# Loading and turning the image at the start of a conv/attention/experts kernel: rows of 3584 bytes, products in column tiles, strided copies

## The chip, the cores and the metric

One Trainium2 chip, all 8 cores; each core computes one of the 8 images of the batch, and nothing is exchanged between them. The metric is the device time of one execution, in microseconds, of the slowest core.

## The reference

x is a batch of 8 images of 56 x 56 pixels with 64 channels in float32. Cut to the parts that matter here:

```
h = groupnorm(x)                        # 32 groups of 2 channels over the 3136 pixels of an image
t = h @ W ; xn = h / |h|                # per pixel, 64 channels
x = x + relu(xn @ xn.T)**2 @ t          # 3136 x 3136 per image
t = x as 3136 tokens
t = t + conformer(layernorm(t))         # ffn, attention over 3136 tokens, conv of 31 taps, ffn
t = t + experts(layernorm(t))           # 16 experts, the best 2 per token
```

The change touches only the load of x into the core and the group norm's statistics.

## The kernel before, in words

**Layout.** The kernel works with channels on partitions: X is 128 x 1568 in float32; partitions 0 to 63 hold the 64 channels of the first half of the tokens (HALF = 1568), partitions 64 to 127 those of the second half. In memory a token's 64 channels lie together, so the image has to be turned. It is loaded into xt with 112 tokens on partitions (TOK = 112), 14 tiles of tokens per half (NHT = 14). TensorE turns tile after tile, four tiles to a PSUM bank (`ps[:, n // 4]`), ScalarE copies each bank to X, and VectorE takes the group norm's statistics from X.

**The order at the start.** The kernel is written per engine, with an order fixed by hand and semaphores between the engines. SyncE first raises 15 semaphores by constants (CREDITS, the free slots of later loops), then issues the two image transfers (load_image, one per half), then 19 loads of weights. ScalarE issues the transfer of the tables (tab, 9 matrices of 128 x 128, the identity being the first) and of wconv_sb, loads its function table, and then waits for turned banks. TensorE waits for both halves of the image (x_loaded) and for tables and wconv_sb (first_loaded), and makes 14 transposes (L297). One transpose takes 128 columns of xt (64 channels of each half) as weights and the identity as what streams through. GpSimd has nothing to do in this block but one memset.

**From the statistics on.** VectorE takes bn_stats over 4 chunks of 392 columns (CH; L365), aggregates them (L367), and a short chain of small steps follows: a product with gnmix (a table other than the identity, L302), three small VectorE steps, another product (L304), two ScalarE steps (L337, L339). Then G, the normalised image, is written (L376), its squares are summed by products (L312), clipped (L379), taken to the power -1/2 by a logarithm and an exponential on ScalarE (L233, L236), and so on to the end of the block at 33 us. The next block's first work on GpSimd is L488, on TensorE L408. Every block ends with all engines.

Of the kernel before, what the change touches and what calls it, by code (L numbers as in the profile page):

```python
# [8 lines left out]
ACT = mybir.ActivationFunctionType  # L9
# [7 lines left out]
NCORES, SIDE, C = 8, 56, 64  # L17
T = SIDE * SIDE
HALF = T // 2
NCH = 4  # L20
CH = HALF // NCH
TOK = 112
NTT = T // TOK
NHT = HALF // TOK
# [43 lines left out]
TAB = {n: i for i, n in enumerate(TABLES)}  # L68
# [8 lines left out]
def build(nc, x, tables, trig, iota, sel, params, dw, w_conv, w_f1u, w_f1d, w_f2u, w_f2d,  # L77
          wqk, wv, wo, w_pw1, w_pw2, w_gate, b_gate, w_e1, w_e2, w_e3, out):
    with ExitStack() as ctx:
        def sb(name, shape, dt=F32):  # L80
            return ctx.enter_context(nc.sbuf_tensor(name, shape, dt))

        def sem(name):
            return ctx.enter_context(nc.semaphore(name))


        tab = sb("tab", [128, len(TABLES), 128])
# [5 lines left out]
        wconv_sb = sb("wconv_sb", [128, 2, C])  # L93
# [12 lines left out]
        sel16 = sb("sel16", [128, EXPERTS // 2, 128], F16)  # L106


        xt = sb("xt", [TOK, NHT, 128])
        X = sb("X", [128, HALF])  # L110
        U = sb("U", [128, HALF])
        G = sb("G", [128, HALF])
        Z = sb("Z", [128, HALF])
# [43 lines left out]
        XM = sb("XM", [ATILE, QT * HEADS, 32], F16)  # L157
        pmx = sb("pmx", [ATILE, QT * HEADS, NQC])
        mx = sb("mx", [ATILE, QT * HEADS])
        st6 = sb("st6", [128, NCH, 6])  # L160
        gn = sb("gn", [128, 8])
        top = sb("top", [TOK, NTT, 8])
        topi = sb("topi", [TOK, NTT, 8], U32)
# [2 lines left out]
        ps = ctx.enter_context(nc.psum_tensor("ps", [128, 8, 512], F32))  # L166


        first_loaded, weights_loaded, prepared = sem("first_loaded"), sem("weights_loaded"), sem("prepared")
        shift_made, shift_applied, eps_made = sem("shift_made"), sem("shift_applied"), sem("eps_made")  # L170
        bias_ready, x_loaded, stored = sem("bias_ready"), sem("x_loaded"), sem("stored")

        def isem(name):
            return sem(name)

        x_turned, x_copied = isem("x_turned"), isem("x_copied")
        gn_stat, gn_step, gn_mean, gn_var, gn_sd, gn_done = [
            isem(n) for n in ("gn_stat", "gn_step", "gn_mean", "gn_var", "gn_sd", "gn_done")]
# [46 lines left out]
        def hcol(c):  # L225
            return slice(c * CH, (c + 1) * CH)
# [10 lines left out]

        def load_image(sp):
            for h in range(2):
                sp.dma_start(xt[:, :, 64 * h:64 * h + 64],  # L240
                             x[HALF * h:HALF * (h + 1), :].rearrange("(n p) c -> p n c", p=TOK)
                             ).then_inc(x_loaded, 16)


        with nc.Block() as block:  # L245

            first_loads = [(tab[:, :, :], tables), (wconv_sb[:, :, :], w_conv)]
            loads = [(par[:, 0:len(PARAMS)], params), (wqk_sb[:, :, :], wqk), (wv_sb[:, :], wv), (f1u[:, :, :], w_f1u),
                     (f2u[:, :, :], w_f2u), (pw1_sb[:, :, :], w_pw1), (stage[0:C], w_e1[0:C]), (stage[C:2 * C], w_e2[C:2 * C]), (stage3, sel),
                     (iota_sb[:, :], iota), (dw_sb[:, :], dw), (f1d[:, :, :], w_f1d), (f2d[:, :, :], w_f2d), (wo_sb[:, :], wo),  # L250
# [2 lines left out]

            @block.sync
            def _(sp):
                for s, n in CREDITS:
                    sp.sem_inc(s, n)
                load_image(sp)
                for dst, src in loads:
                    sp.dma_start(dst, src).then_inc(weights_loaded, 16)  # L260

            NB = (NHT + 3) // 4
# [20 lines left out]
            @block.tensor  # L283
            def _(pe):
                def supports(first, end):
                    for i, (j, p, m, h, lo) in enumerate(pieces[:end]):
                        if i >= first:
                            mm = pe.matmul(ps[p:p + m, j // TB, C * (j % TB):C * (j % TB) + C], G[:, lo:lo + m],
                                           wconv_sb[:, h, :], start=True, stop=True)
                            if i == len(pieces) - 1 or pieces[i + 1][0] // TB > j // TB:  # L290
                                mm.then_inc(t_ready, 1)


                pe.wait_ge(x_loaded, 32)
                pe.wait_ge(first_loaded, 16 * len(first_loads))
                for n in range(NHT):
                    mm = pe.transpose(ps[:, n // 4, TOK * (n % 4):TOK * (n % 4 + 1)], xt[:, n, :], tab[0:TOK, TAB["ident"], 0:TOK])  # L297
                    if n % 4 == 3 or n == NHT - 1:
                        mm.then_inc(x_turned, 1)

                pe.wait_ge(gn_step, 1)
                pe.matmul(ps[:, 4, 0:1], tb("gnmix"), gn[:, 0:1], start=True, stop=True).then_inc(gn_mean, 1)  # L302
                pe.wait_ge(gn_step, 4)
                pe.matmul(ps[:, 5, 0:1], tb("gnmix"), gn[:, 4:5], start=True, stop=True).then_inc(gn_var, 1)  # L304


                pe.wait_ge(x_copied, NB)
                pe.wait_ge(gn_done, 1)
                supports(*SUPPORTS_AT[0])
                for c in range(NCH):  # L310
                    pe.wait_ge(gsq_ready, c + 1)
                    pe.matmul(ps[:, 4 + c, 0:CH], tb("sum"), SQ[:, hcol(c)], start=True, stop=True).then_inc(nrm_ready, 1)  # L312
                supports(*SUPPORTS_AT[1])

                for u in range(2 * NCH):
                    c, h = u // 2, u % 2
                    if u == 0:
                        pe.wait_ge(gn_done, 1)
                    pe.wait_ge(xn_ready, c + 1)
                    if u >= 4 and h == 0:  # L320
                        pe.wait_ge(lo_ready, u - 2)
                    half = slice(C * h, C * (h + 1))
                    pe.matmul(ps[:, 4 + u % 4, 0:CH], tb(f"dup{h}")[half], Z[half, hcol(c)], start=True, stop=True).then_inc(dup_ready, 1)
                supports(*SUPPORTS_AT[2])

            @block.scalar
            def _(act):
                for dst, src in first_loads:
                    act.dma_start(dst, src).then_inc(first_loaded, 16)
                act.preload_act_table_set(LN_EXP)  # L330
                for k in range(NB):
                    cols, n = bank_cols(k)
                    act.wait_ge(x_turned, k + 1)
                    act.activation(X[:, cols], ps[:, k, 0:n], ACT.Copy).then_inc(x_copied, 1)
                act.wait_ge(gn_var, 1)
                act.wait_ge(eps_made, 2)
                act.activation(gn[:, 5:6], ps[:, 5, 0:1], ACT.Ln, bias=pc("eps5")).then_inc(gn_sd, 1)  # L337
                act.wait_ge(gn_sd, 1)
                act.activation(gn[:, 6:7], gn[:, 5:6], ACT.Exp, scale=-0.5).then_inc(gn_sd, 1)  # L339
                for c in range(NCH):  # L340
                    act.wait_ge(gn_done, c + 1)
                    act.activation(SQ[:, hcol(c)], G[:, hcol(c)], ACT.Square).then_inc(gsq_ready, 1)
                act_power(act, 0, lambda c: act.wait_ge(nclip_ready, c + 1), nsd_ready, ninv_ready,
                          lambda c: SQ[:, hcol(c)], RS, 0.0, -0.5, NCH)
                for u in range(2 * NCH):
                    c, h = u // 2, u % 2
                    act.wait_ge(dup_ready, u + 1)
                    act.activation(XHL[:, 0, HALF * h + CH * c:HALF * h + CH * (c + 1)], ps[:, 4 + u % 4, 0:CH], ACT.Copy).then_inc(hi_ready, 1)
                for k in range(NTB):
                    act.wait_ge(t_ready, k + 1)  # L350
                    n = min(TB, KT - TB * k)
                    full = n - (k == NTB - 1)
                    if full:
                        act.activation(T0[:, TB * k:TB * k + full, :],
                                       ps[:, k, 0:C * full].rearrange("p (j c) -> p j c", c=C), ACT.Copy).then_inc(t_copied, 1)
                    if k == NTB - 1:
                        act.activation(T0[KDUP:128, KT - 1, :], ps[KDUP:128, k, C * full:C * full + C], ACT.Copy).then_inc(t_copied, 1)

            @block.vector
            def _(dve):  # L360
                dve.memset(pc("eps5"), EPS).then_inc(eps_made, 1)
                dve.memset(pc("eps_sq"), EPS * EPS).then_inc(eps_made, 1)
                for c in range(NCH):
                    dve.wait_ge(x_copied, min(NB, ((c + 1) * CH + 4 * TOK - 1) // (4 * TOK)))
                    dve.bn_stats(st6[:, c, :], X[:, hcol(c)]).then_inc(gn_stat, 1)  # L365
                dve.wait_ge(gn_stat, NCH)
                dve.bn_aggr(gn[:, 0:2], st6[:, :, :]).then_inc(gn_step, 1)  # L367
                dve.wait_ge(gn_mean, 1)
                dve.tensor_copy(gn[:, 2:3], ps[:, 4, 0:1]).then_inc(gn_step, 1)
# [5 lines left out]
                for c in range(NCH):  # L375
                    dve.tensor_scalar(G[:, hcol(c)], X[:, hcol(c)], gn[:, 2:3], gn[:, 6:7], ALU.subtract, ALU.mult).then_inc(gn_done, 1)  # L376
                for c in range(NCH):
# [5 lines left out]
                for u in range(2 * NCH):  # L383
                    c, h = u // 2, u % 2
                    cols = slice(HALF * h + CH * c, HALF * h + CH * (c + 1))
# [725 lines left out]
        with nc.Block() as block:  # L1111
            NB = (NHT + 3) // 4
# [602 lines left out]
```

## Time and profile before

| | |
|---|---|
| three executions | 963.63, 965.31, 1032.08 us |
| median | 965.31 us |
| the profiled execution | 966.75 us |
| its span, slowest core (core 7) | 965.0 us |
| spans of the 8 cores | 956.7 to 965.0 us |
| granted TensorE clock, mean by core | 0.978 to 0.991 |

The profiled execution's time is 1.75 us above its span: what lies around the first and last instruction. Of the three executions the one at 1032.08 us is a disturbed one. The work discussed here lies in the first 14 us of the span.

### The profile page before, as it was taken

How to read it: one execution, taken by the hardware profiler on the slowest of the kernel's cores; microseconds unless marked ns; L12 is line 12 of the kernel's file. 1: busy time of each engine (PE TensorE's matmuls, PEld its weight loads, DVE VectorE, ACT ScalarE, POOL GpSimd, SP SyncE). 2: the span in 40 equal slices, each digit the busy share in tenths (PEclk: the TensorE clock that was granted, in tenths of full speed). 3: DMA queues.
4: the chain of work that ended last, by engine and by line, in shares of the span. 5: the costliest groups of instructions: out<-in, count | busy, mean ns of one | idle time of the engine just before them, and what ended most of it. 6: DMA issues, size and time to landing. Idle time of an engine off the chain costs nothing. (4 is left out here: it accounts for less than half of the span.)

```text
span 965.0 us, 19593 instructions; the slowest of 8 cores (956.7 to 965.0 us)
## 1 busy us (share of the span) xinstructions
PE 884.9 (92%) x7992; PEld 331.6 (34%) x7992; DVE 700.4 (73%) x997; ACT 647.9 (67%) x1266; POOL 147.9 (15%) x136
## 2 busy tenths in 40 slices
PE   4999999889898999999989989999898997899998
PEld 3543443334333332222222222223244443333333
DVE  3678776467799998988989879920159648877775
ACT  3655655874356768888888878899863476565654
POOL 0599100017000000000000000000100001343433
PEclk9999999999699999999999999999999999999999
DMA  8000000006100000000000000000000000000000
GB/s 209 2 1 1 2 1 1 0 1 169 33 2 2 2 2 1 1 2 1 2 2 1 2 1 1 2 2 1 2 0 1 1 1 1 5 6 6 6 6 11
DMA packets 11290, 11.92 MB, mean 12 GB/s; under 512 B 8288, under 2 KB 9120, under 8 KB 11040
## 3 DMA queue, kind: packets, MB, share of 16 engines
q1 hardware_dynamic: 10400, 8.41, 3.6%
q0 software_dynamic: 512, 1.61, 0.6%
q8 instruction: 63, 1.03, 0.4%
q10 hardware_dynamic: 288, 0.66, 0.2%
q14 instruction: 27, 0.22, 0.1%
HBM read 5.05 MB, written 0.80 MB: 6 GB/s over the span
## 5 line engine op out<-in xcount | busy, mean ns | idle before, releaser
L1060 ACT ACTIVATE PR<-ps 128x512 f32<-128x512 f32 (+2 forms) x700 | 334.3, 638 | 96.0 <-PE ps L1022 93.1
L742 DVE TENSOR_REDUCE pmx<-ps 128x2 f32<-128x896 f32 x343 | 356.3, 1087 | 47.6 <-PE ps L730 44.8
L1022 PE MATMUL ps<-QB,KB 98*32 98x512 f16 (+2 forms) x2800 | 204.1, 363 | 14.0 <-ACT QB L775 7.2
L992 PE MATMUL ps<-PR,V 128*32 128x512 f32 (+2 forms) x1400 | 167.4, 553 | 1.1 <-ACT PR L1060 1.1
L453 DVE TENSOR_TENSOR PR<-PR 128x784 f32<-128x784 f32 x100 | 97.9, 1032 | 33.7 <-ACT PR L533 33.7
L1022 PEld LDWEIGHTS ps<-QB,KB 98*32 98x32 f16 x2800 | 62.6, 95 | 159.8 <-ACT PR L1060 103.1
L533 ACT ACTIVATE PR<-ps 128x784 f32<-128x784 f32 x100 | 76.0, 827 | 53.8 <-PE ps L408 53.2
L730 PE MATMUL ps<-G,hall 64*128 64x448 f16 x560 | 93.2, 363 | 11.0 <-DVE pmx L742 10.9
L1266 ACT ACTIVATE PR<-ps 128x448 f32<-128x448 f32 x112 | 61.2, 549 | 49.1 <-PE ps L1216 48.1
L1297 DVE TENSOR_TENSOR PR<-PR,ps 128x448 f32<-128x448 f32 x112 | 69.3, 621 | 31.5 <-ACT PR L1266 31.5
L427 PE MATMUL ps<-PR,V 128*64 128x392 f32 x400 | 73.5, 501 | 1.9 <-DVE PR L453 1.9
L1576 POOL TENSOR_SCALAR X<-X,par 128x392 f32<-128x392 f32 x4 | 5.1, 1286 | 455.7 <-POOLq L965 455.7
L1216 PE MATMUL ps<-XHL,e_hi 64*128 64x448 f16 x448 | 71.2, 352 | 0.4 <-DVE V L1439 0.4
L1310 POOL TENSOR_TENSOR PR<-PR 128x448 f32<-128x448 f32 x48 | 54.5, 1136 | 98.7 <-DVE PR L1286 98.7
L730 PEld LDWEIGHTS ps<-G,hall 64*128 64x128 f16 x560 | 24.9, 93 | 114.8 <-DVE pmx L742 56.2
L1136 PE MATMUL ps<-PR,e 128*64 128x448 f32 x224 | 54.5, 564 | 5.1 <-DVE PR L1286 5.1
L408 PE MATMUL ps<-XHL 64*128 64x392 f16 x600 | 57.6, 327 | 1.0 <-PEq L245 0.9
L1216 PE MATMUL ps<-XHL,e_lo 64*128 64x448 f16 x224 | 49.3, 349 | 0.0
L1074 DVE COPY XHL<-ps 128x512 f32<-128x512 f32 (+2 forms) x7 | 4.3, 621 | 58.8 <-PE ps L992 58.8
L992 PEld LDWEIGHTS ps<-PR,V 128*32 128x32 f32 x1400 | 35.7, 111 | 28.7 <-ACT PR L1060 13.1
L573 PE MATMUL ps<-QB,tab 128*128 128x392 f32 x80 | 35.1, 520 | 4.6 <-DVE QB L609 2.6
L408 PEld LDWEIGHTS ps<-XHL 64*128 64x128 f16 x600 | 26.1, 94 | 36.4 <-issue 20.6
(222 smaller groups left out, 902.8 us busy)
## 6 DMA issues: line engine op xcount, KB each, us to landing
KB<-in_w_e SPq DMA_DIRECT2D x2, 512.0 KB, 8.6
QB<-Z SPq DMA_DIRECT2D x8, 112.0 KB, 2.6
KB<-G SPq DMA_DIRECT2D x8, 112.0 KB, 3.3
xt<-in_x SPq DMA_DIRECT2D x2, 392.0 KB, 7.0
out<-V SPq DMA_DIRECT2D x7, 112.0 KB, 2.0
QB<-Z SPq DMA_DIRECT2D x8, 84.0 KB, 2.8
KB<-G SPq DMA_DIRECT2D x8, 84.0 KB, 2.6
tab<-in_tables ACTq DMA_DIRECT2D x1, 576.0 KB, 4.3
```

The source lines that it names most:

```text
L408: mm = pe.matmul(ps[:, 2 * s + h, 0:CH], XHL[rows, key_part, key0(j):key0(j) + 128], XHL[rows, part, ds(i * CH + HALF * h, CH)], start=(t ...
L427: mm = pe.matmul(ps[64 * h:64 * h + 64, 6 + i % 2, 0:CH], T0[:, k, :], SM[:, n % NSM, CH * h:CH * (h + 1)], start=(k == 0), stop=(k == KT ...
L453: dve.tensor_tensor(SM[:, n % NSM, :], r, r, ALU.mult).then_inc(simsq_ready, 1)
L533: act.activation(RL[:, n % RELU_SLOTS, :].rearrange("p (h n) -> p h n", h=2), ps[:, 2 * s:2 * s + 2, 0:CH], ACT.Relu).then_inc(relu_ready, 1)
L730: mm = pe.matmul(ps[:, bank + e, 0:QC], q, k, start=True, stop=True)
L742: dve.tensor_reduce(pmx[:, 2 * n:2 * n + 2, kc:kc + 1], ps[:, 3 + 2 * (g % 2):5 + 2 * (g % 2), 0:QC], AX.X, ALU.max).then_inc(max_read[g % ...
L992: mm = pe.matmul(ps[32 * h:32 * h + 32, 7, 0:w], V[:, k, 32 * h:32 * h + 32], PR[:, k % PV_SLOTS, h, 0:w], start=(k == 0), stop=(k == KT - 1))
L1022: mm = pe.matmul(ps[KEY_TILE * q:KEY_TILE * (q + 1), score_bank(i, n), 0:AWIDTHS[i]], KB[0:MROW + 2, h, keys], QB[0:MROW + 2, h, chunk(i)] ...
L1060: act.activation(PR[:, j % PV_SLOTS, h, 0:AWIDTHS[i]], ps[:, score_bank(i, n), 0:AWIDTHS[i]], ACT.Exp).then_inc(exp_ready, 1)
L1216: mm = pe.matmul(ps[:, 2 * s + k, 0:QC], w[rows, e, :], XHL[rows, part, ds(i * QC, QC)], start=(n == 0), stop=(n == len(terms) - 1))
L1266: act.activation(SL[:, e % NH, :], ps[:, 2 * hidden_slot(i, e), 0:QC], ACT.Silu).then_inc(gsilu_ready, 1)
L1297: dve.tensor_tensor(HB[:, e % NH, :], SL[:, e % NH, :], ps[:, 2 * hidden_slot(i, e) + 1, 0:QC], ALU.mult).then_inc(hid_ready, 1)
```

## The change

The image is read as 112 rows per half, each row 14 consecutive tokens of 64 channels: 3584 bytes in one piece, where before each partition got 14 pieces of 256 bytes per half. A tile n now holds the tokens n, n + 14, n + 28, ... of a half. Each tile is turned by two ordinary products instead of one transpose, one per half; each uses 64 columns of the array (weights xt[:, h, n, :], 112 x 64), and writes its own 64 partitions of PSUM. ScalarE puts the turned columns at their places in X by a copy whose writes step by 14 elements (56 bytes). VectorE's statistics are taken over 14 strided groups of 112 instead of 4 chunks of 392. SyncE issues the image's two transfers ahead of the 15 credits. ScalarE issues the identity alone first, then the rest of the tables, then wconv_sb; TensorE waits for image and identity ahead of the products, and for the rest ahead of the product with gnmix.

```diff
-        xt = sb("xt", [TOK, NHT, 128])
+        xt = sb("xt", [TOK, 2, NHT, C])
         X = sb("X", [128, HALF])
+        XT = X[:, :].rearrange("c (p n) -> c n p", n=NHT)
-        st6 = sb("st6", [128, NCH, 6])
+        NSTAT = NHT
+        st6 = sb("st6", [128, NSTAT, 6])
+        ident_loaded = sem("ident_loaded")
         def load_image(sp):
             for h in range(2):
-                sp.dma_start(xt[:, :, 64 * h:64 * h + 64],
-                             x[HALF * h:HALF * (h + 1), :].rearrange("(n p) c -> p n c", p=TOK)
-                             ).then_inc(x_loaded, 16)
+                sp.dma_start(xt[:, h], x[HALF * h:HALF * (h + 1), :].rearrange("(p n) c -> p n c", p=TOK)).then_inc(x_loaded, 16)
-            first_loads = [(tab[:, :, :], tables), (wconv_sb[:, :, :], w_conv)]
+            first_loads = [(tab[:, TAB["ident"], :], tables[:, TAB["ident"], :]), (tab[:, 1:, :], tables[:, 1:, :]), (wconv_sb[:, :, :], w_conv)]
             def _(sp):
+                load_image(sp)
                 for s, n in CREDITS:
                     sp.sem_inc(s, n)
-                load_image(sp)
                 pe.wait_ge(x_loaded, 32)
-                pe.wait_ge(first_loaded, 16 * len(first_loads))
+                pe.wait_ge(ident_loaded, 16)
                 for n in range(NHT):
-                    mm = pe.transpose(ps[:, n // 4, TOK * (n % 4):TOK * (n % 4 + 1)], xt[:, n, :], tab[0:TOK, TAB["ident"], 0:TOK])
+                    for h in range(2):
+                        mm = pe.matmul(ps[C * h:C * (h + 1), n // 4, TOK * (n % 4):TOK * (n % 4 + 1)], xt[:, h, n, :], tab[0:TOK, TAB["ident"], 0:TOK], start=True, stop=True)
                     if n % 4 == 3 or n == NHT - 1:
                         mm.then_inc(x_turned, 1)
+                pe.wait_ge(first_loaded, 16 * (len(first_loads) - 1))
                 pe.wait_ge(gn_step, 1)
-                for dst, src in first_loads:
-                    act.dma_start(dst, src).then_inc(first_loaded, 16)
+                for n, (dst, src) in enumerate(first_loads):
+                    act.dma_start(dst, src).then_inc(first_loaded if n else ident_loaded, 16)
-                    act.activation(X[:, cols], ps[:, k, 0:n], ACT.Copy).then_inc(x_copied, 1)
+                    act.activation(XT[:, 4 * k:4 * k + n // TOK, :], ps[:, k, 0:n].rearrange("c (n p) -> c n p", p=TOK), ACT.Copy).then_inc(x_copied, 1)
-                for c in range(NCH):
-                    dve.wait_ge(x_copied, min(NB, ((c + 1) * CH + 4 * TOK - 1) // (4 * TOK)))
-                    dve.bn_stats(st6[:, c, :], X[:, hcol(c)]).then_inc(gn_stat, 1)
-                dve.wait_ge(gn_stat, NCH)
+                for g in range(NSTAT):
+                    dve.wait_ge(x_copied, g // 4 + 1)
+                    dve.bn_stats(st6[:, g, :], XT[:, g, :]).then_inc(gn_stat, 1)
+                dve.wait_ge(gn_stat, NSTAT)
```

## Rows read from the trace of the kernel before

**Rows 1.** The page: busy shares of the engines over the whole span.
```profile
span 965.0 us, 19593 instructions; the slowest of 8 cores (956.7 to 965.0 us)
PE 884.9 (92%) x7992; PEld 331.6 (34%) x7992; DVE 700.4 (73%) x997; ACT 647.9 (67%) x1266; POOL 147.9 (15%) x136
```

**Rows 2.** Waits in the first 14 us: engine, line, waited for: us.
```profile
PE ps L297 <- DMA xt<-in_x: 9.6, 1, 9.6
ACT X L334 <- PE ps L297: 8.1, 3, 7.7
```

**Rows 3.** Timeline, transfers as issued: start, length of issue, engine, line, names.
```profile
0.74 0.38 ACTq L329 DMA_DIRECT2D tab<-in_tables  x1
1.16 0.45 ACTq L329 DMA_DIRECT2D wconv_sb<-in_w_conv  x1
1.63 1.28 ACT L330 ACT_TABLE_LOAD   x1 [1.63 <-PEq L1705]
1.64 1.16 SPq L240 DMA_DIRECT2D xt<-in_x  x2
2.84 4.76 SPq L260 DMA_DIRECT2D par<-in_params  x1
```

**Rows 4.** DMA page of 2.0 to 4.4 us (tables alone), and landings of whole run.
```profile
DMA packets 158, 0.58 MB, mean 240 GB/s; under 512 B 7, under 2 KB 36, under 8 KB 158
...
xt<-in_x SPq DMA_DIRECT2D x2, 392.0 KB, 7.0
tab<-in_tables ACTq DMA_DIRECT2D x1, 576.0 KB, 4.3
```

**Rows 5.** Stretches: busy of five engines, PEclk (granted clock), DMA share, GB/s.
```profile
1.00:2.00 1.00, 0.00 (x0) 0.00 (x0) 0.00 (x0) 0.37 (x1) 0.00 (x0) 1.00 0.00 0
2.00:3.00 1.00, 0.00 (x0) 0.00 (x0) 0.00 (x0) 0.92 (x1) 0.00 (x0) 1.00 0.61 124
3.00:4.00 1.00, 0.00 (x0) 0.00 (x0) 0.00 (x0) 0.00 (x0) 0.00 (x0) 1.00 1.01 318
...
6.00:7.00 1.00, 0.00 (x0) 0.00 (x0) 0.00 (x0) 0.00 (x0) 0.00 (x0) 1.00 0.83 188
...
20.00:22.00 2.00, 2.00 (x5) 1.05 (x4) 1.13 (x2) 0.53 (x1) 0.00 (x0) 1.00 1.15 340
```

**Rows 6.** Timeline from the first transpose to the normalised image.
```profile
9.57 2.87 PE L297 MATMUL ps<-tab,xt 112*128 112x112 f32 x14 [9.57 <-DMA xt<-in_x]
...
12.11 0.79 ACT L334 ACTIVATE X<-ps 128x448 f32<-128x448 f32 x2 [0.20 <-PE ps L297]
...
12.69 1.04 DVE L365 BATCH_NORM_STATS2 st<-X 128x6 f32<-128x392 f32 x2 [0.18 <-ACT X L334]
...
13.76 0.26 DVE L367 BATCH_NORM_AGGREGATE gn<-st 128x2 f32<-128x24 f32 x1
...
14.08 0.59 PE L302 MATMUL ps<-gn,tab 128*128 128x1 f32 x2 [1.63 <-DVE gn L367]
```

**Rows 7.** Lines L297, L334, L365: durations in ns min/median/max, first and last start.
```profile
L297 PE MATMUL ps<-tab,xt x14: 394/394/448, 9.6 to 12.1; 112*128 112x112 f32 x14
...
L334 ACT ACTIVATE X<-ps x4: 353/546/547, 10.6 to 12.6; 128x448 f32<-128x448 f32 x3, 128x224 f32<-128x224 f32 x1
...
L365 DVE BATCH_NORM_STATS2 st<-X x4: 550/568/569, 11.2 to 13.2; 128x6 f32<-128x392 f32 x4
```

**Rows 8.** Timeline, products of 64 columns of the array (L653), later in the kernel.
```profile
182.68 1.15 PE L648 MATMUL ps<-Z,f1u 64*128 64x392 f32 x4
...
186.52 2.88 PE L653 MATMUL ps<-PR,f1d 128*64 128x392 f32 x8 [2.69 <-ACT PR L663]
187.23 0.24 PEld L653 LDWEIGHTS ps<-PR,f1d 128*64 128x64 f32 x2 [0.42 <-issue]
187.88 0.24 PEld L653 LDWEIGHTS ps<-PR,f1d 128*64 128x64 f32 x2 [0.42 <-issue]
...
191.05 1.54 PE L653 MATMUL ps<-PR,f1d 128*64 128x392 f32 x8
```

**Rows 9.** Stretches, columns as in Rows 5: the same two groups' surroundings.
```profile
186.00:189.30 3.30, 2.78 (x8) 0.77 (x8) 0.00 (x0) 2.38 (x5) 0.00 (x0) 0.50 0.00 0
189.30:192.70 3.40, 3.40 (x20) 1.55 (x20) 0.69 (x2) 2.03 (x4) 0.00 (x0) 1.00 0.00 0
```

**Rows 10.** Line L312, weight loads and products: durations in ns, first and last start.
```profile
L312 PEld LDWEIGHTS ps<-QB,tab x8: 191/335/337, 18.4 to 22.3; 128*128 128x128 f32 x8
L312 PE MATMUL ps<-QB,tab x8: 492/861/967, 18.5 to 22.6; 128*128 128x392 f32 x8
```

**Rows 11.** Timeline from the first products of L288 to the next block.
```profile
17.04 1.79 ACT L342 ACTIVATE QB<-G 128x392 f32<-128x392 f32 x4 [0.55 <-DVE G L376]
...
17.15 1.51 PE L288 MATMUL ps<-wconv_sb,G 128*128 128x64 f32 x6 [1.20 <-DVE G L376]
...
24.37 0.94 ACT L236 ACTIVATE QB<-QB 128x392 f32<-128x392 f32 x2
...
33.88 0.17 POOL L488 MEMSET shift<- 64x96 f32 x1 [32.99 <-POOLq L245]
```

**Rows 12.** Lines on tile gw: L1448 reads every eighth element, L1467 adjacent ones.
```profile
L1467 DVE TENSOR_TENSOR V<-V,gw x4: 218/384/550, 809.9 to 827.3; 112x64 f32<-112x64 f32 x2, 112x384 f32<-112x384 f32 x2
L1448 DVE TENSOR_TENSOR gw<-top x2: 165/183/201, 808.0 to 817.3; 112x4 f32<-112x4 f32 x1, 112x24 f32<-112x24 f32 x1
```

More of the change, by code:

```diff
@@ L239, in load_image @@
             for h in range(2):
-                sp.dma_start(xt[:, :, 64 * h:64 * h + 64],
-                             x[HALF * h:HALF * (h + 1), :].rearrange("(n p) c -> p n c", p=TOK)
-                             ).then_inc(x_loaded, 16)
+                sp.dma_start(xt[:, h], x[HALF * h:HALF * (h + 1), :].rearrange("(p n) c -> p n c", p=TOK)).then_inc(x_loaded, 16)
         with nc.Block() as block:
-            first_loads = [(tab[:, :, :], tables), (wconv_sb[:, :, :], w_conv)]
+            first_loads = [(tab[:, TAB["ident"], :], tables[:, TAB["ident"], :]), (tab[:, 1:, :], tables[:, 1:, :]), (wconv_sb[:, :, :], w_conv)]
+            assert TAB["ident"] == 0
             loads = [(par[:, 0:len(PARAMS)], params), (wqk_sb[:, :, :], wqk), (wv_sb[:, :], wv), (f1u[:, :, :], w_f1u),
```

## The prediction

> **What bounds the kernel now.** Over the span TensorE is busy 92% [rows 1], but that mean says nothing of the stretch in question. I read the waits of the first 14 us next: TensorE does nothing until 9.57 us, when the image's transfer has landed, and ScalarE waits for TensorE [rows 2]. From there the timeline shows one chain with no slack: 14 transposes, the last copy, the last statistics, the aggregate at 13.76, the product with gnmix at 14.08 [rows 6]. Everything to the end of the block at 33 us hangs on it, and the next block starts after all engines [rows 11]. So what is won or lost up to the end of the aggregate (14.02 us) should come through to the end nearly one to one. The stretch is 1.5% of the span; 2%, about what a measurement of this kernel can tell from no change, is 19 us. Nothing here can reach that.
>
> **The landing of the image.** SyncE's first image issue is at 1.64; ScalarE's first is at 0.74, when both engines are past the start [rows 3]. The difference is the 15 credits, 0.9 us. After the change the image is issued at 0.74 and 1.15. The credits come behind; their readers are loops in the next block, so they cost nothing. The first bytes of the tables move after 2 us [rows 5], 1.3 us after their issue; the image's can do the same. ScalarE's third transfer moves its table load from 1.63 to some 2.05, hidden until the first copy at over 8 us.
> Rate: large pieces moved at 124 GB/s in the first of the stretches, then 318, and 340 later [rows 5]; the tables alone had a mean of 240 [rows 4]. The 256-byte pieces of the image went at 188 at the DMA engines' busy share of 0.83 [rows 5]. That is what the longer pieces improve.
> Ahead of the last image byte lie the image (0.80 MB) and the identity (0.065), and, as they are issued at the same moment as the second half, perhaps the rest of the tables (0.52 MB). Image and identity alone: 0.12 MB by 3.0, the other 0.75 MB at 318 GB/s is 2.35 us, so 5.35; with 0.3 us for the landing 5.7. With the tables' rest: (1.39 - 0.12) / 0.318 = 4.0, so 7.0 and 7.3. At the mean rate of 240 from 2.2 on with all of it: 8.3. The queues look even to me, so near the second: TensorE starts at 7.1, 2.5 us earlier; the ends are 5.7 and 8.3.
> The Trainium skill, "DMA: Bandwidth & Descriptors", section on queues, rings and completion order, speaks against the split: an SDMA engine takes turns between the queues that have work, so the tables' rest isn't held behind the image merely because it was issued later. By that rule the start is 7.3 rather than 5.7. The trace leaves it open: with the image issued 0.9 us behind the tables, 0.58 MB of the bytes up to 4.4 us were nearly all the tables' [rows 4].
>
> **The products.** 14 transposes start 0.19 us apart, (2.87 - 0.394) / 13 [rows 6, 7]. A float32 product is two instructions: L302 is one call and shows as x2 [rows 6]. So 28 calls are 56 instructions. What one costs: eight instructions with 64 columns of the array took 2.88 us at a granted clock of 0.50 (1.2 GHz), with weight loads in pairs 0.65 us apart, and 1.54 us at 1.00 (2.4 GHz) [rows 8, 9]. So two halves of the array run side by side, and a pair costs 0.65 us for 392 columns, 1.66 ns per column; for 112 columns that is 0.187 us. Which clock holds? The column for the granted clock reads 1.00 up to 34 us, but L312 goes from 861 ns to 492 within its eight instructions, with last start 22.6 [rows 10]; the slow ones match the rate at 0.50. Until about 22 us the array therefore runs at the lower level. Sum: 28 pairs x 0.187 = 5.2 us, against 14 x 0.19 = 2.66: +2.6 us. That is the change's price. Weight loads: 64 columns took 0.24 us [rows 8], 128 took 0.335 [rows 10], so 64 more cost 0.10; if the two loads of a pair share one path, a slot is 0.20 and the sum 5.7. If the clock rises within the phase, as it did 3.6 us after L312's first start [rows 10], the last 1.6 us halve: -0.8. I take +2.6 - 0.3 = +2.3 (0.3 for cores where the rise falls inside), ends +1.8 and +3.1.
>
> **Copies and statistics.** A bank now takes TensorE 1.5 us, a copy 0.55 us [rows 7]: hidden for the first three banks. A statistic over 392 takes 568 ns [rows 7] and follows its predecessor after 0.47 [rows 6]; scaled to 112 elements, at 1.04 ns each (from 64 to 384 elements, 218 to 550 ns [rows 12]), it takes 0.28 alone and 0.18 behind another. Four to a bank are 0.8 us: hidden too. On the path is only the last bank. Before: from the last transpose's start at 12.05 to the aggregate's end 14.02, 1.97 us. After, without a penalty for the stride: product 0.39, gap 0.1, copy of 224 columns 0.35, two statistics 0.46, aggregate of 84 instead of 24 values 0.33, gaps 0.06: 1.70, so -0.27.
> Strided float32: the only narrow row is L1448, reading every eighth element: 20 more elements cost 36 ns, 1.8 ns each, against 1.04 adjacent [rows 12]; a factor of 1.7. Put on the last copy (its 224 columns beyond the fixed part are 0.19 us [rows 7]) and on two statistics of 0.12 us that is +0.13 and +0.16: the tail comes to 2.0, no change. At a factor of 4 it would be +1.0 in all, and a bank's copy 1.1 us, still hidden. I take 0, ends -0.3 and +1.0.
> The Trainium skill, "SBUF — State Buffer", note on cachelines, says that accesses which each touch a new 16-byte line pay a penalty; 56 bytes apart all do. By that rule the tail is 2.0 rather than 1.70, and the sum -0.2 rather than -0.5; the trace agrees, with its 1.8 ns against 1.04.
>
> **The wait for the rest of the tables.** It stands behind the products at 12.4; tables and wconv_sb should be there by 8.5. Nothing is queued behind it but what needs the tables. Cost 0. If it came late, gnmix would show it.
>
> **Sum.** -2.5 (landing) + 2.3 (products) + 0 (tail) = -0.2; the aggregate ends at 13.8 instead of 14.02. Against the profiled execution's 966.75 that is 966.5; that execution lies 1.4 above the median, so against the median of the runs shown 965.1. I forecast 965.1 us. Its own range goes from best ends (-3.9 + 1.8 - 0.3 = -2.4) to worst (-1.3 + 3.1 + 1.0 = +2.8).
>
> **Rivals.**
> A. The clock stays up. Products instead of transposes bring dense work from 7 to 12 us. If the clock rises there and holds until 18 us, L288 and L312 run at the full level: then ScalarE's eight steps of 0.52 bound, from 19.4 to 23.6 instead of 25.3 [rows 11]; -1.7 on top, 963.4 us. Against it: a pause of 2.69 us on TensorE, behind 1.15 us of work at 182.68, was followed by 0.50 [rows 8, 9]; here 4.7 us hold only four small products.
> B. The other side: the products don't run in pairs. If short products of the two halves, with 112 columns, wait for each other's weights, 56 x 0.187 = 10.5 us, +5.2 on the sum: 970.3 us, slower than before. It decides from a pair time of 0.20 us on (where the change is even). For it: the weight load of 0.24 us is longer than the 0.187 it has to hide behind, in [rows 8] it had 0.65. Against it: the transposes with their longer weights ran at 0.19 apart [rows 6].
> C. The image lands hardly earlier, because eight cores and the tables' rest share what memory gives (124 to 240 GB/s held): TensorE starts at 9.0; +1.9, 967.0 us, slower too.
> D. Image ahead of the tables' rest: start 5.7, -1.4: 963.7 us.
>
> **How the numbers follow.** Forecast 0.45, A 0.13, B 0.12, C 0.13, D 0.17. Executions of the unchanged kernel differ by 1.7 us (963.63 and 965.31) and the profiled one by 1.4 more. Taking in A, C and D with that, and leaving out B, the range is 962.0 to 968.0. All cases lie within 1%: same 0.985, faster over 2% 0.005, slower over 2% 0.01.
>
> **What would show it.** TensorE's first product at 7.1 (5.7: D; 9: C); 56 instructions from there in 5.2 us (10.5: B; under 4.5: the clock rose inside); tail from last product to aggregate 2.0 us; gnmix's product waiting for the aggregate, not for a transfer; L312 at 861 ns again (A: 492 from the first); L488 at about 33.7. I would be wrong altogether if something late in the span moved, such as other stretches at 0.50, which is more than this sum: the cores of one execution differ by 8 us for the same program [rows 1].

## The result, and the profile after

The changed kernel is slower: 967.8 us against 965.0 us, medians of 22 executions each; the ratio is 1.003, 95% interval 1.0022 to 1.0039, or +2.9 us (+2.1 to +3.8). That is within 2% and just inside the upper end of the forecast range (968.0), but I had forecast a gain of 0.2 us, and it is a loss clear of noise.

The start of the block, timeline of the slowest core of the changed kernel (core 4), beside [rows 6]:

```profile
8.32 5.50 PE L300 MATMUL ps<-tab,xt 112*64 112x112 f32 x56 [8.32 <-DMA xt<-in_x]
...
13.12 1.32 ACT L338 ACTIVATE X<-ps 128x448 f32<-128x448 f32 x2 [0.55 <-PE ps L300]
...
14.09 1.59 DVE L369 BATCH_NORM_STATS2 st<-X 128x6 f32<-128x112 f32 x6 [0.38 <-ACT X L338]
...
15.72 0.53 DVE L371 BATCH_NORM_AGGREGATE gn<-st 128x2 f32<-128x84 f32 x1
...
16.40 0.56 PE L306 MATMUL ps<-gn,tab 128*128 128x1 f32 x2 [2.58 <-DVE gn L371]
```

TensorE starts 1.25 us earlier than in [rows 6], works 5.50 us instead of 2.87, and the aggregate ends at 16.25 instead of 14.02. The lines behind this, with durations in ns, beside [rows 7]:

```profile
L300 PE MATMUL ps<-tab,xt x56: 394/394/449, 8.3 to 13.4; 112*64 112x112 f32 x56
...
L338 ACT ACTIVATE X<-ps x4: 574/940/942, 10.1 to 13.9; 128x448 f32<-128x448 f32 x3, 128x224 f32<-128x224 f32 x1
...
L369 DVE BATCH_NORM_STATS2 st<-X x14: 330/334/353, 11.1 to 15.4; 128x6 f32<-128x112 f32 x14
...
L371 DVE BATCH_NORM_AGGREGATE gn<-st x1: 534/534/534, 15.7 to 15.7; 128x2 f32<-128x84 f32 x1
```

A single core's landing is noisy, so the table has the mean over the eight cores of one profiled execution of each kernel, read from the same lines of each core. "Start" is the first transpose or product, "turning" from there to the start of the last one, "tail" from that to the aggregate's end, "block's end" the first instruction of GpSimd in the next block (us).

| kernel | start | turning | tail | aggregate | block's end |
|---|---|---|---|---|---|
| before | 9.40 | 2.48 | 1.97 | 13.85 | 33.59 |
| changed | 8.40 | 4.84 | 2.96 | 16.20 | 36.14 |
| difference | -1.00 | +2.36 | +0.99 | +2.35 | +2.55 |

The start is the least certain of these: the changed kernel's transfers started TensorE at 9.08 and 8.90 in two of the experiments below (e2, e3), so 1.00 us is the gain of one execution. The block's end moved by 2.55 us of the 2.9 measured. From there to the last instruction the cores need 927.1 us before and 925.9 after in the mean of these two executions; over all undisturbed executions a core's span is 962.5 us in the mean for the changed kernel and 959.8 to 960.4 for the kernel before in the four measurements beside the experiments, 2.1 to 2.7 apart, so the start of the block accounts for the loss. Block's end on core 4, beside [rows 11]:

```profile
36.25 0.17 POOL L492 MEMSET shift<- 64x96 f32 x1 [35.37 <-POOLq L246]
```

Two more views. The granted clock on core 7 of the changed kernel, columns as in [rows 5], and its products. The third line holds the gnmix chain, the fourth L316, which is L312 of before:

```profile
8.40:11.70 3.30, 3.30 (x36) 3.30 (x38) 0.53 (x3) 0.95 (x2) 0.00 (x0) 1.00 1.04 266
11.70:15.10 3.40, 1.19 (x24) 0.97 (x20) 3.02 (x13) 2.17 (x3) 0.00 (x0) 1.00 1.03 221
15.10:18.50 3.40, 1.14 (x4) 1.00 (x4) 1.35 (x6) 0.46 (x2) 0.00 (x0) 0.50 1.01 210
18.50:25.30 6.80, 6.29 (x14) 4.11 (x15) 3.24 (x7) 3.38 (x8) 0.00 (x0) 0.50 0.62 168
...
L300 PE MATMUL ps<-tab,xt x56: 259/394/447, 8.4 to 12.6; 112*64 112x112 f32 x56
```

The clock rose within the products (at 11.7 us; the last ones take 259 ns) and was back at 0.50 (1.2 GHz) before L316, whose instructions take 861 ns in the median again as in [rows 10]. (The 1.00 of the first line is again the column's reading ahead of any change of the clock, as in [rows 5]; L300's 394 ns are the lower level's.) And the transfer of the image on core 4, DMA share and GB/s in the last two columns:

```profile
2.00:3.00 1.00, 0.00 (x0) 0.00 (x0) 0.00 (x0) 0.85 (x1) 0.00 (x0) 1.00 0.70 113
3.00:4.00 1.00, 0.00 (x0) 0.00 (x0) 0.00 (x0) 0.43 (x1) 0.00 (x0) 1.00 0.99 332
4.00:5.00 1.00, 0.00 (x0) 0.00 (x0) 0.00 (x0) 0.00 (x0) 0.00 (x0) 1.00 0.88 280
5.00:6.00 1.00, 0.00 (x0) 0.00 (x0) 0.00 (x0) 0.00 (x0) 0.00 (x0) 1.00 1.12 273
6.00:7.00 1.00, 0.00 (x0) 0.00 (x0) 0.00 (x0) 0.00 (x0) 0.00 (x0) 1.00 0.91 226
```

The 318 GB/s I counted with were reached in one microsecond of these five (332); the mean of the five is 245.

### The profile page after: what moved, and what is told of

Read it like the earlier page. It is cut to its first block and busy times, and to the rows that moved or that the text cites. A ratio compares the mean times of both kernels' runs of the same rounds, so it can differ in the third digit from the quotient of the medians.

```text
span 964.2 us, 19689 instructions; the slowest of 8 cores (958.4 to 964.2 us)
## 1 busy us (share of the span) xinstructions
PE 883.8 (92%) x8034; PEld 332.1 (34%) x8034; DVE 702.3 (73%) x1007; ACT 647.5 (67%) x1266; POOL 147.9 (15%) x136
## 5 line engine op out<-in xcount | busy, mean ns | idle before, releaser
L734 PE MATMUL ps<-G,hall 64*128 64x448 f16 x560 | 92.3, 360 | 11.8 <-DVE pmx L746 11.7
```

The costliest lines, as they stand in the source:

```text
L734: mm = pe.matmul(ps[:, bank + e, 0:QC], q, k, start=True, stop=True)
```

## The experiments

Twelve kernels. Theory after the result: the rest of the tables takes every second turn from the image; the products cost what was forecast; the strided copies and the aggregate of 84 values make the tail. Diffs are against the kernel named in each.

**e1. Tables behind the image** (against the changed kernel):

```diff
 load_image(sp)
+for dst, src in first_loads[1:]:
+    sp.dma_start(dst, src).then_inc(first_loaded, 16)
-for n, (dst, src) in enumerate(first_loads):
-    act.dma_start(dst, src).then_inc(first_loaded if n else ident_loaded, 16)
+act.dma_start(*first_loads[0]).then_inc(ident_loaded, 16)
```

> The changed kernel with one thing other: the rest of the tables and wconv_sb are issued by SyncE behind the two image transfers, on the same queue, not by ScalarE beside them. Theory (the tables' pieces take every second turn of the DMA engines from the image): the first product starts near 6.5 us instead of 8.4 (mean over the cores), the aggregate ends 1.9 us earlier, and so does the block; about 0.2% faster than the changed kernel, level with the kernel before or up to 0.1% slower. Rival (memory, read by eight cores at once, sets the rate whatever is queued beside the image): first product still at 8 us or later, time as that of the changed kernel, 0.3% above the kernel before.

Measured: start 7.39, aggregate 15.12, block's end 35.09; ratio to the kernel before 1.0005 (0.9992 to 1.0019). The tables' rest beside the image costs 1.0 us (1.1 at the aggregate), little over half of what I expected: alone, the image did not land at 6.5 either, and the rival's 8 us is out too. Each start is that of one execution; with the other executions of the same transfers (9.08 and 8.90 beside, 7.18 behind) it is 1.0 to 1.9 us.

**e2. Plain copies** (against the changed kernel; X's columns then stand in another order than the rest of the kernel takes):

```diff
-act.activation(XT[:, 4 * k:4 * k + n // TOK, :], ps[:, k, 0:n].rearrange("c (n p) -> c n p", p=TOK), ACT.Copy)
+act.activation(X[:, cols], ps[:, k, 0:n], ACT.Copy)
-    dve.bn_stats(st6[:, g, :], XT[:, g, :]).then_inc(gn_stat, 1)
+    dve.bn_stats(st6[:, c, :], X[:, hcol(c)]).then_inc(gn_stat, 1)
```

> The changed kernel with the copies written one column beside the other and the statistics over 4 chunks of 392, as before the change; the tokens then stand in X in another order, so this part of the computation is changed. Theory (the stride of 56 bytes makes ScalarE's copy slow, and the aggregate of 84 values takes twice as long): a copy of 448 columns takes 0.55 us instead of 0.94, the aggregate 0.26 instead of 0.53, and the time from the last product's start to the aggregate's end 2.0 us instead of 2.8; 0.8 us, 0.1%, faster than the changed kernel. Rival (the copy is slow because TensorE writes PSUM beside it in pairs): the copy stays at 0.9 us.

Timeline of its core 7, beside the first fence above:

```profile
10.18 5.12 PE L300 MATMUL ps<-tab,xt 112*64 112x112 f32 x56 [10.18 <-DMA xt<-in_x]
...
14.96 0.79 ACT L338 ACTIVATE X<-ps 128x448 f32<-128x448 f32 x2 [0.94 <-PE ps L300]
15.54 1.04 DVE L369 BATCH_NORM_STATS2 st<-X 128x6 f32<-128x392 f32 x2 [0.92 <-ACT X L338]
16.61 0.26 DVE L371 BATCH_NORM_AGGREGATE gn<-st 128x2 f32<-128x24 f32 x1
```

Two copies in 0.79 us instead of 1.32, beside the same pairs of products; the tail is 1.81 (mean) instead of 2.96. So the stride makes the copies slow, not TensorE's writes, and strides and 14 small groups together cost 1.15 us, where I had expected 0.8. Ratio 1.0011 (1.0001 to 1.0021), with a start of 9.08 in its profile.

**e3. Transposes** (against the changed kernel; the tokens then stand in other places of X than the rest of the kernel takes):

```diff
-for h in range(2):
-    mm = pe.matmul(ps[C * h:C * (h + 1), ...], xt[:, h, n, :], ...)
+mm = pe.transpose(ps[:, ...], xflat[:, 128 * n:128 * (n + 1)], ...)
```

> The changed kernel with 14 transposes over 128 adjacent columns of the loaded rows in place of 28 products; the tokens then land in other places of X, so this part of the computation is changed. Theory (the products cost 28 pairs of 0.187 against 14 transposes of 0.19): TensorE's phase shrinks from 5.3 to 2.9 us, but the strided copies of 0.94 us then exceed the 0.75 us that a bank takes, and become the bound: some 2.2 us gained at the aggregate, not 2.6; time about that of the kernel before. Rival (products cost nothing that the copies would not cost anyway): under 1 us gained.

Its core 4, copies, statistics and aggregate:

```profile
9.62 2.86 ACT L338 ACTIVATE X<-ps 128x448 f32<-128x448 f32 x4 [6.19 <-PE ps L300]
10.60 3.60 DVE L369 BATCH_NORM_STATS2 st<-X 128x6 f32<-128x112 f32 x14 [9.70 <-ACT X L338]
14.23 0.53 DVE L371 BATCH_NORM_AGGREGATE gn<-st 128x2 f32<-128x84 f32 x1
```

Turning takes 2.48 us again, start to aggregate 6.19 instead of 7.80 (means): 1.6 gained of the 2.4, and of the 2.2 that I had expected. The bound is VectorE, not the copies as I had thought: 14 strided statistics without a pause, 0.26 us each. Start 8.90, ratio 1.0006 (0.9992 to 1.0019).

**e4. Long pieces, the old order** (against the changed kernel): credits first, all tables in one transfer, TensorE waits for image, tables and wconv_sb.

```diff
+for s, n in CREDITS:
+    sp.sem_inc(s, n)
 load_image(sp)
-for s, n in CREDITS:
-    sp.sem_inc(s, n)
-first_loads = [(tab[:, TAB["ident"], :], ...), (tab[:, 1:, :], ...), (wconv_sb[:, :, :], w_conv)]
+first_loads = [(tab[:, :, :], tables), (wconv_sb[:, :, :], w_conv)]
```

> The changed kernel with the transfers in the order of the kernel before: credits first, all tables in one transfer, TensorE waits for image, tables and wconv_sb. It holds the long pieces alone. Theory (the order gained little, the pieces something): the image is issued 0.9 us later than in the changed kernel, with the tables ahead of it; 0.59 MB of tables, then 0.80 MB of image at 240 to 320 GB/s: first product at 8.0 to 8.6, as in the changed kernel (8.4), and the time within 0.1% of it. Rival (the early issue gave the whole 1.0 us): first product at 9.4, 0.1% slower than the changed kernel.

Start 10.24, aggregate 18.08, ratio 1.0042 (1.0027 to 1.0057). My theory that the order gave little fell, and so did the rival's 9.4: with the tables ahead, the long pieces landed even later than the short ones of the kernel before.

**e5. Short pieces** (against the changed kernel):

```diff
-xt = sb("xt", [TOK, 2, NHT, C])
+xt = sb("xt", [TOK, 2, NHT, C + 16])[:, :, :, 0:C]
```

> The changed kernel with one thing other: each token's 64 channels go to a place of their own in the row (16 elements left free behind each), so that the image is cut in 256-byte pieces again. Order, products, copies as in the changed kernel. Theory (at the start, with eight cores loading, the long pieces took 200 to 230 ns each instead of 140 and so went no faster than the short ones): the first product starts at 8.4 to 8.9, as with long pieces (8.4, 9.1 and 8.9 in three profiled executions), or earlier. Rival (the long pieces gave the gain): the image's 3136 pieces of 18 ns take turns with the tables' 4096-byte ones and land at 9.5 or later, time 0.1% above that of the changed kernel.

Start 11.11, aggregate 18.77; ratio 1.0051 (1.0035 to 1.0068). The theory fell clearly, the rival holds: beside the tables' rest, long pieces land 2.0 to 2.7 us earlier (8.40, 9.08 and 8.90 in the changed kernel, e2 and e3). From 3 to 6 us on core 4, the changed kernel first, by queue (q1 is SyncE's, q10 ScalarE's; packets, MB, share of 16 engines):

```profile
q1 hardware_dynamic: 180, 0.59, 68.0%
q10 hardware_dynamic: 197, 0.30, 31.7%
```

and with short pieces:

```profile
DMA packets 578, 0.52 MB, mean 173 GB/s; under 512 B 481, under 2 KB 481, under 8 KB 578
...
q10 hardware_dynamic: 99, 0.40, 55.1%
q1 hardware_dynamic: 479, 0.12, 17.6%
```

In the same 3 us the image gets 0.12 MB instead of 0.59, in 479 packets beside the 99 of the tables' queue. On the other cores it is 0.11 to 0.20 MB instead of 0.5 to 0.6.

**e6. The order alone** (against the kernel before): the order of the change with 256-byte pieces, transposes and plain copies; its diff is the change's lines on load_image's place, first_loads, ident_loaded and TensorE's two waits.

> The kernel before with the changed order of transfers alone: image ahead of the credits, identity first, the rest of the tables behind it, TensorE waiting for image and identity only. 256-byte pieces, transposes, plain copies. Theory (order gives the whole of the earlier landing): first transpose at 8.4 to 8.9 instead of 9.4, aggregate at 12.9 to 13.3, the time 0.05 to 0.1% below the kernel before. Rival (short pieces lose against the tables' long ones when they take turns piece by piece): first transpose at 9.5 or later, time as before or above.

Start 10.89, aggregate 15.34, 1.5 us later than before; ratio 1.0011 (1.0001 to 1.0022). Core 0 from 4.5 to 6.5 us:

```profile
q10 hardware_dynamic: 84, 0.33, 71.0%
q1 hardware_dynamic: 68, 0.02, 3.7%
```

The theory fell, and the rival holds: 68 image pieces of 256 bytes go beside 84 packets of the tables' queue, 68 x 256 bytes against 0.33 MB, a twentieth. On the other cores it is 62 to 233 beside 74 to 102. In the changed kernel, with pieces of nearly one size, the two queues also came out near one for one (180 beside 197), but in e5 not (479 beside 99). So it is shown that short pieces get far fewer bytes beside long ones; that each turn is one piece is not shown. By the Trainium skill ("DMA: Bandwidth & Descriptors", queues, rings and completion order) a DMA engine takes turns between the queues that have work, a packet of some 9 to 17 descriptors at a time; that both queues move here agrees with the turns, while these counts do not settle the size of one.

**e7. Short pieces, tables behind** (against e6, edit as in e1).

> The kernel before with image and identity first and the rest of the tables and wconv_sb behind the image on SyncE's queue; 256-byte pieces, transposes, plain copies. Theory: nothing but the identity stands beside the image; 196 pieces of 18 ns per DMA engine are 3.5 us, from 1.9, at the busy share of 0.8 to 1 that they had: first transpose at 6.3 to 7.0, earlier than with the long pieces in the same place (7.4), aggregate at 11, the time 0.25 to 0.3% below the kernel before. Rival (memory sets one rate for all pieces): first transpose at 7.4 as there, 0.2% below.

Start 7.70, aggregate 12.15, block's end 32.38; ratio 0.9989 (0.9977 to 1.0000). The gain is there, the start of 6.3 to 7.0 is not: 7.70 lies near the long pieces' 7.39 (7.18 in e9). e8 has the same transfers and starts at 8.24, so with nothing beside the image the long pieces land 0.3 to 1.1 us earlier, and 0.5 of that is what one execution differs from another.

**e8. Statistics from PSUM** (against e7), each copy waiting for its bank's statistics, 7 groups of 224 columns instead of 4 of 392, and G waiting for the copies:

```diff
-    dve.bn_stats(st6[:, c, :], X[:, hcol(c)]).then_inc(gn_stat, 1)
+    dve.bn_stats(st6[:, g, :], ps[:, g // 2, 2 * TOK * (g % 2):2 * TOK * (g % 2 + 1)]).then_inc(gn_stat, 1)
-    act.wait_ge(x_turned, k + 1)
+    act.wait_ge(gn_stat, min(2 * (k + 1), NSTAT))
```

> As the previous kernel, and VectorE takes the statistics straight from PSUM, 7 of 224 columns, ahead of ScalarE's copy of the same bank; the copies then lie beside the aggregate and the gnmix chain. Theory (the last copy and half of the last statistics leave the path): from the last transpose to the aggregate's end 1.1 us instead of 1.97, the aggregate at 10.2; 0.35% below the kernel before. Rival (the copies, now waiting for the statistics, come late for G): the gain stays under 0.3 us over the previous kernel.

Tail 1.43 instead of 1.97, but start 8.24, so the aggregate is at 12.15 again; block's end 32.03, ratio 0.9987 (0.9978 to 0.9997). The tail gains 0.54 us of the 0.87 expected, and the landing took as much back; the aggregate at 10.2 that I had expected was far off. The block's end is 0.35 us earlier than in e7.

**e9. Long pieces and products with both** (against the changed kernel, edits of e1 and e8).

> The changed kernel with the rest of the tables and wconv_sb behind the image, and the statistics taken from PSUM (7 of 224 columns) ahead of each copy; long pieces, products and strided copies stay, the copies now off the path. Theory (nothing but the products is left of the change's price): first product at 7.4 to 8, products 4.8 us, 1.45 us to the aggregate's end, the aggregate at 13.8 to 14.2: within 0.1% of the kernel before. Rival (the strided copies still bind, as G waits for the last one): the time from the aggregate to the block's end grows by 0.3 us or more over 19.9.

Start 7.18, turning 4.88, tail 1.24, aggregate 13.31, block's end 33.50; ratio 1.0005 (0.9985 to 1.0025). As the theory had it, within an interval of 0.2% either way: the change's layout gets level with the kernel before when its order and tail are mended; the price of the products stays. From the aggregate to the block's end it takes 20.19 us, 0.29 above the 19.9 named and so at the edge of the rival's 0.3; but e7 with plain copies needs 20.23 for the same stretch, so this does not speak for the rival.

**e10. The image in four stages** (against e8):

```diff
-for h in range(2):
-    sp.dma_start(xt[:, :, 64 * h:64 * h + 64], ...).then_inc(x_loaded, 16)
+for k in range((NHT + 3) // 4):
+    for h in range(2):
+        sp.dma_start(xt[:, 4 * k:4 * k + n, 64 * h:64 * h + 64], ...).then_inc(xk_loaded[k], 16)
```

> Short pieces, transposes, identity first, rest of the tables behind, statistics from PSUM, and the image loaded by 8 transfers, one for each bank's four tiles and half, each bank with a semaphore of its own. Theory (the transposes then run beside the load, and behind the last byte only two of them are left): first transpose at 4 to 5, last at 8.0 to 8.5, the aggregate at 9.5 to 10 against 12.15 in the kernel without stages; 0.4 to 0.5% faster than the kernel before. Rival (eight transfers land together, because the DMA engines don't work them off in order): last transpose at 9.5 or later, no gain over the kernel without stages.

Start 4.96, last transpose 8.98, aggregate 10.27, ratio 0.9978 (0.9965 to 0.9992). On core 4:

```profile
9.82 0.34 DVE L375 BATCH_NORM_AGGREGATE gn<-st 128x2 f32<-128x42 f32 x1
12.99 0.58 PE L311 MATMUL ps<-gn,tab 128*128 128x1 f32 x2 [3.82 <-DMA wconv_sb<-in_w_conv]
```

The last transpose is later than the 8.0 to 8.5 expected, but the aggregate comes 1.9 us earlier than in e8. The product with gnmix then stands until wconv_sb has landed: the stall has moved (1.78 us in the mean), and the block's end (31.92) gains only 0.1.

**e11. Short pieces, the old order** (against e4, edit of e5).

> The changed kernel with the order of the kernel before and with 256-byte pieces; products and strided copies stay. Beside the same with long pieces (first product at 10.24) it shows the length of the pieces alone, when the tables are ahead. Theory (behind the tables the long pieces are no faster, as memory sets the pace): first product at 9.0 to 9.7, as the transposes of the kernel before (9.40), and 0.5 us or more earlier than with long pieces. Rival (the 10.24 of that one execution is chance or belongs to something else in the changed kernel): 10 us or later here too.

Start 9.84, aggregate 17.49, ratio 1.0034 (1.0022 to 1.0045). Between the two: 0.4 us earlier than with long pieces and 0.4 later than the same transfers in the kernel before. Behind the tables, the length of the pieces gains nothing; whether long ones lose there isn't settled by one execution each.

**e12. gnmix ahead** (against e10):

```diff
+first_loads = [(tab[:, k, :], tables[:, k, :]) for k in (TAB["ident"], TAB["gnmix"])] + [...]
-pe.wait_ge(first_loaded, 16 * (len(first_loads) - 1))
 pe.wait_ge(gn_step, 1)
...
 pe.wait_ge(x_copied, NB)
+pe.wait_ge(first_loaded, 16 * (len(first_loads) - 2))
```

> The kernel with the image in four stages, and gnmix as a second 64 KB transfer of ScalarE behind the identity; TensorE waits for the other tables and wconv_sb only ahead of the products with wconv_sb. In the kernel without this edit the product with gnmix waited 1.8 us (mean over the cores) behind the aggregate for wconv_sb to land. Theory (that wait is all that kept the earlier aggregate from the block's end): aggregate at 10.3 to 10.7 as there or up to 0.3 later for the 64 KB more, no wait behind it, the block's end at 30.3 to 30.8 instead of 31.9: 0.35% faster than the kernel before. Rival (the tables ahead of the chain's later products come late too and the wait only moves): block's end at 31.5 or later.

Core 0, and its block's end:

```profile
6.80 2.55 PE L306 MATMUL ps<-tab,xt 112*128 112x112 f32 x10 [1.65 <-DMA xt<-in_x]
...
9.83 0.34 DVE L377 BATCH_NORM_AGGREGATE gn<-st 128x2 f32<-128x42 f32 x1
10.23 0.58 PE L311 MATMUL ps<-gn,tab 128*128 128x1 f32 x2 [0.87 <-DVE gn L377]
...
30.11 0.17 POOL L499 MEMSET shift<- 64x96 f32 x1 [29.23 <-POOLq L250]
```

Aggregate 10.10, block's end 29.92 in the mean, 2.0 us before that of e10 and 3.7 us before that of the kernel before; ratio 0.9959 (0.9947 to 0.9972). This is 0.41% faster than the kernel before, and so faster than both.

The landings side by side (start of TensorE, us; several values are several kernels with the same transfers):

| | short pieces (256 bytes) | long pieces (3584 bytes) |
|---|---|---|
| tables ahead (old order) | 9.40, 9.84 | 10.24 |
| tables' rest beside (the change's order) | 10.89, 11.11 | 8.40, 8.90, 9.08 |
| tables' rest behind | 7.70, 8.24 | 7.39, 7.18 |

## Why the prediction was wrong, point by point

Two terms of the sum failed, both the same way: the landing gave 1.0 us instead of 2.5, and the tail cost 1.0 us instead of 0. They turned -0.2 into +2.35 at the aggregate. That the time still fell inside the range is luck of its width: the landing missed even its own worst end (1.3 us gained), and the tail lay on its own (+1.0).

**Where the chain is: right.** The aggregate moved by 2.35 us, the block's end by 2.55.

**The landing: the step that failed most.** "TensorE starts at 7.1, 2.5 us earlier"; it started at 8.40, 1.0 earlier. Of the inputs, the queues were indeed even in packets (180 beside 197), which was my choice; the rate was not 318 GB/s, as it fell to 280, 273 and 226 in the following microseconds. My upper end of 8.3, at the tables' mean rate of 240 GB/s [rows 4], was near (8.40, and 8.90 and 9.08 in e3 and e2); I had taken a one-microsecond row for a rate. I also gave the longer pieces and the new order a common gain. The runs part them: with short pieces the order alone loses 1.5 us (e6), with long ones the same order wins 1.2 to 1.8 over e4; the long pieces win 2.2 beside the tables and 0.3 to 1.1 with nothing beside; and putting the tables' rest behind the image would have given 1.0 to 1.9 more. The order's worth hangs on the length of the pieces, so a common gain for both could not have been right.

**The products: right.** Forecast +2.3, measured +2.36. The pairs ran side by side at 1.66 ns per column at the lower clock: rival B is out. The rise of the clock inside the phase, foreseen for some cores, came on three of eight: there the last product starts 4.80, 4.17 and 4.24 us after the first, on the other five 5.10. That is 0.26 us in the mean where I had taken 0.3 off, a guess that came out well.

**The tail: the second step that failed.** "I take 0"; measured +0.99 (forecast ends -0.3 and +1.0). On core 4 it took 2.83 us against the 2.0 of my sum, and the terms can be told apart. From the last product's start to the last copy's end: 1.02 (13.42 to 14.44), forecast 0.97. From there to the end of the statistics: 1.24 instead of 0.62. The aggregate with its gap: 0.57 instead of 0.39; 84 values take 0.53, 60 more than before, which cost 0.27 us. So the largest miss is a wait and not a price. A statistic of 0.334 us, 0.25 behind another, is what my factor of 1.7 gave (0.36 and 0.26). But "hidden too" for the first banks was wrong in one place: the last bank is only half a bank, 0.75 us of products, while the third bank's copy and four statistics take 0.94 + 1.10. VectorE works through six statistics in a row to the end (14.09 to 15.68 in the first fence), so the third bank's are on the path as well. The 56-byte stride counts in both: a copy costs (0.940 - 0.574) / 224 = 1.63 ns per column against (0.546 - 0.353) / 224 = 0.86 [rows 7], a factor of 1.9 for the 1.7 read from L1448. e2 shows that all of the added tail goes with the stride and the small groups. On the three cores with the early clock the tail is 3.05 to 3.28 us, as copies and statistics did not get faster: half of what the clock saved in the products came back here.

**The tables' wait: right for this kernel**, where TensorE waits for the aggregate (2.58 us in the first fence). e10 shows what it costs once the cover is gone: 1.78 us.

**Rivals.** The sum of the terms as measured, -1.0 + 2.4 + 1.0, is rival C's event (an image that lands hardly earlier: 8.4 for its 9.0, against my 7.1) in two thirds of its size, on top of a tail I had put at its best guess instead of its end. C's cause, memory shared by eight cores, is neither shown nor ruled out. Rival A came true in its first half on three cores: the clock rose in the products, then was at 0.50 again before L316, so nothing was gained after them. Rival D needs the tables behind the image, and even then TensorE starts at 7.2 to 7.4, not 5.7.

**Left open:** what holds the load of the image to 226 to 280 GB/s behind its second microsecond, with eight cores loading, isn't shown; a run with fewer cores loading was not tried.

## What to carry to other kernels

Before moving a transfer ahead in a queue, see what runs beside it: a transfer of short pieces gets few bytes beside one of long pieces, and what helps is to put the rival's bytes behind, on the same queue, not beside. Take a transfer's rate from a stretch as long as the transfer, and cost a strided copy at about twice its plain price with its whole pipeline to the end, the last partial stage above all. When one landing is all there is to wait for, stage it and let the work run beside it, and look at once for the next landing in line: staging brought the aggregate 1.9 us forward and the block's end only 0.1, until gnmix went ahead (2.0 more). With the tables behind and the statistics from PSUM it makes 3.7 us, more than any change of pieces gave.

## What the runs showed of the hardware, unexpected

- 256-byte pieces beside 4096-byte ones: the image got 0.02 MB and the tables 0.33 MB in 2 us (e6, core 0), 68 pieces beside 84; in 3 us of e5 (core 4) 0.12 and 0.40 MB, 479 beside 99.
- With nothing but the identity beside them, 3584-byte pieces land only 0.3 to 1.1 us sooner than 256-byte ones for 0.80 MB (7.39 and 7.18 against 7.70 and 8.24).
- bn_aggr took 0.26 us for 24 values, 0.34 for 42 and 0.53 for 84.
- The granted clock of core 7 rose to 1.00 (2.4 GHz) at 11.7, within the products, and fell to 0.50 at 15.1, TensorE having stood still from the last product's end at 12.9 on; L316 began at the lower level again.
